# Full-chip fused layer: state row on TensorE in column groups, x first, block 0 in high and low parts, border work moved

**Profile.** How to read it: one execution, slowest core, us unless ns; L and a number is a source line. 1 busy time by engine, 2 the same in 40 slices (tenths; PEclk the granted TensorE clock), 3 DMA queues, 4 the chain that set the end, 5 groups by cost and what they waited for, 6 DMA issues and landing times.

```text
span 111.2 us, 1983 instructions; the slowest of 8 cores (110.1 to 111.2 us)
## 1 busy us (share of the span) xinstructions
PE 103.5 (93%) x634; PEld 89.1 (80%) x634; DVE 79.3 (71%) x279; ACT 66.6 (60%) x175; POOL 44.3 (40%) x113
## 2 busy tenths in 40 slices
PE   6999869999999999999999999997988999999890
PEld 6999658888688667888978987966867999999790
DVE  0198925896982689797679896886886778878261
ACT  4102032879960634888988878376477778788700
POOL 6514177778884303512305404143343431441200
PEclk9999999988888899999999999999999999999999
DMA  1989999999400000000000000000000000000112
GB/s 29 179 329 318 291 283 356 286 339 340 151 0 0 0 0 0 9 0 0 3 0 0 0 6 0 0 0 0 0 0 6 0 0 0 0 3 6 47 47 94
DMA packets 3998, 8.68 MB, mean 78 GB/s; under 512 B 586, under 2 KB 1108, under 8 KB 3732
## 3 DMA queue, kind: packets, MB, share of 16 engines
q1 hardware_dynamic: 3988, 8.56, 24.7%
HBM read 8.03 MB, written 0.52 MB: 77 GB/s over the span
## 4 chain that ended last, share of the span: by engine, by line
PE 63%; DVE 14%; ACT 10%; POOL 4%; DMA 4%; issue 2%; POOLq 0%; SPq 0%; DVEq 0%
PE XA L614 7%; PE T L543 6%; PE A L347 5%; PE BB L568 5%; PE A L359 4%; PE BB L572 4%; DMA vec<-vectors 4%; PE T L347 3%; POOL rstd L911 3%; PE A L463 3%; ACT NRM L721 3%; DVE X L1274 2%; DVE NRM L1048 2%; ACT SQ L791 2%; PE A L354 2%; PE XA L347 2%
## 5 line engine op out<-in xcount | busy, mean ns | idle before, releaser
L917 POOL TENSOR_TENSOR rstd<-ss,mhalf 128x1 f32<-128x1 f32 x24 | 14.9, 632 | 30.5 <-ACT SQ L791 30.5
L911 POOL TENSOR_TENSOR rstd<-ve,mhalf 128x1 f32<-128x1 f32 x16 | 9.2, 586 | 21.3 <-ACT NRM L721 16.1
L814 ACT ACTIVATE G<-T,vec,gam 128x256 f32<-128x256 f32 x24 | 12.2, 562 | 4.2 <-PE T L543 4.2
L721 ACT ACTIVATE NRM<-X,sbias 128x256 f32<-128x256 f32 x12 | 6.1, 508 | 8.7 <-DVE sbias L1030 8.5
L543 PE MATMUL T<-ident,NRM 128*128 128x128 f32 x48 | 9.4, 295 | 1.0 <-ACT NRM L799 0.7
L1017 DVE CAST GH<-G 128x256 fp32r<-128x256 f32 x20 | 5.9, 293 | 5.1 <-ACT G L814 4.8
L543 PEld LDWEIGHTS T<-ident,NRM 128*128 128x128 f32 x48 | 5.0, 141 | 4.4 <-ACT NRM L799 3.8
L614 PE MATMUL XA<-CT,BN 128*128 128x256 f32 x32 | 8.3, 411 | 0.0
L642 PE MATMUL T<-SQ 128*128 128x128 f32 x40 | 7.1, 360 | 1.0 <-DVE SQ L1318 1.0
L642 PEld LDWEIGHTS T<-SQ 128*128 128x128 f32 x40 | 6.9, 272 | 1.0 <-DVE SQ L1318 1.0
L568 PE MATMUL BB<-GH,W 128*128 128x256 f32 x48 | 7.7, 282 | 0.0
(11 more groups left out here) (261 smaller groups left out, 293.2 us busy)
## 6 DMA issues: line engine op xcount, KB each, us to landing
QI<-q SPq DMA_DIRECT2D x6, 256.0 KB, 14.1
WF<-scales SPq DMA_DIRECT2D x6, 256.0 KB, 14.1
BN<-lru_b SPq DMA_DIRECT2D x1, 1024.0 KB, 11.3
CT<-lru_c SPq DMA_DIRECT2D x1, 1024.0 KB, 13.2
X<-x SPq DMA_DIRECT2D x2, 256.0 KB, 5.4
WFOLD<-w_fold SPq DMA_DIRECT2D x1, 512.0 KB, 6.3
WGATE<-w_gates SPq DMA_DIRECT2D x1, 512.0 KB, 7.6
WP<-w_p SPq DMA_DIRECT2D x2, 256.0 KB, 7.9
```

What stands on the lines that cost most here:

```text
L721: act.activation(NRM[:, t], X[:, t], ACT.Square, scale=1.0 / math.sqrt(D), bias=sbias[:, t:t + 1], accum_out=ve[:, t:t + 1]).then_inc(ln_v ...
L814: act.activation(G[j][:, c], T[:, c, 0:PT], ACT.Gelu, scale=gam[:, b, c:c + 1], bias=col(V_BET + b, c)).then_inc(g_done, 1)
L911: pool.tensor_tensor(rstd[:, t:t + 1], ve[:, t:t + 1], mhalf[:], ALU.pow).then_inc(ln_rstd, 1)
L917: pool.tensor_tensor(rstd[:, t:t + 1], ss[:, t:t + 1], mhalf[:], ALU.pow).then_inc(ff_rstd, 1)
```

**Starting point.**

| what | value |
|---|---|
| time, median of 3 runs | 111.76 us (111.65 to 112.35) |
| profiled execution, its own time | 113.23 us |
| its span on the slowest core | 111.2 us (cores 110.1 to 111.2) |
| TensorE matmul busy | 103.5 us, 93% |
| TensorE weight loads busy | 89.1 us, 80% |
| VectorE busy | 79.3 us, 71% |
| ScalarE busy | 66.6 us, 60% |
| GpSimd busy | 44.3 us, 40% |
| HBM read | 8.03 MB, in the first 31 us or so |

**Reference program.**

```python
x = x + attn_a(layernorm(x))   # GELU branch times a gated linear recurrence along the sequence, then Wp3
x = x + ffn(layernorm(x))      # three blocks: h = h + linear(gelu(layernorm(linear(h))))
x = x + attn_b(layernorm(x))   # one step of a complex linear recurrence
x = x + ffn(layernorm(x))      # the same ffn weights again
# linear: w = q / 7.5 - 1, times a scale for each 16 inputs, plus bias, plus a LoRA product of rank 32
# attn_b: xn = lam * x_state + gamma * (B u);  y = 2 * Re(C xn) + D u
```

**Modification.** The list of the change:

- The vectors and the fold's weights become one transfer, behind the first pair of x. The warm-up falls from 20 to 15 matmuls. VectorE normalises x ahead of the work on the vectors, TensorE turns it ahead of the fold, and ScalarE, not VectorE, copies it.
- The scaling of BN moves from VectorE to ScalarE, between the gates.
- The state row is formed by TensorE in the prelude: state n is column 0 of a 32-column stationary tile whose other columns are zero, and four such tiles write four groups of 32 partitions of XB. ScalarE copies the result, and the matmul with ones sums it over partitions, now in the prelude too.
- Block 0 of the first pass uses high and low parts like the others, so its weights are split in the prelude and not at the border, and its activations are split as well.
- Half of the LRU fold moves behind the first half of the last projection. The transfer of weight 1 moves ahead of the bias rows and of CT.
- At the border the state row's work and the splits of weights 0 and 1 are gone, and the turns, copies and updates of the second pair are interleaved tile by tile.

```diff
-CENTRED_LATE = (2, 4)
+CENTRED_LATE = (0, 2, 4)
 CHAIN = (5, 0, 6, 0, 0, 0)
-WARM_UP = 20
+WARM_UP = 15
...
-            return (i - 2) % NLIN + 1
+            return i + 1
 
         def gn(use, b, j):
 
-            return NPAIR * (ffn(use, b) - 1) + j
+            return NPAIR * ffn(use, b) + j
...
             pair(0)
-            sy.dma_start(vec[:], vec_d).then_inc(ld["vec"], 16)
-            sy.dma_start(WFOLD[:], wfold_d).then_inc(ld["fold"], 16)
+            sy.dma_start(FOLDVEC[:], fold_vec_d).then_inc(ld["fold"], 16)
...
             ff_weight(0)
+            ff_weight(1)
             sy.wait_ge(rows_zero, 1)
             sy.dma_start(rows[0:NROW - 1], rows_d).then_inc(ld["rows"], 16)
             sy.dma_start(rows[LOW_ROW:LOW_ROW + NROW - 1], rows_d).then_inc(ld["rows"], 16)
             sy.dma_start(CT[:], c_d).then_inc(ld["c"], 16)
-            for i in range(1, NLIN):
+            for i in range(2, NLIN):
...
-                if (use, b) == (0, 0):
-                    for i in range(TPP):
-                        for k in range(KC):
-                            pe.wait_ge(n_hi, ln + KC * j + k + 1)
-                            ins = pe.matmul(out[i], H[j][:, k, i * P:(i + 1) * P], WF[0][:, k, :], start=False, stop=(k == KC - 1))
-                        ins.then_inc(a_mm, 1)
-                    return
-
                 def high_share(i, k):
...
+            def state_columns():
+
+                pe.wait_ge(state_done, 1)
+                pe.wait_ge(wf_done, 1)
+                for n in range(2 * SC):
+                    g = n % (P // RANK)
+                    ins = pe.matmul(XB[g * RANK:(g + 1) * RANK, 0, :], st[:, n, :], CT[:, n // SC, n % SC, :],
+                                    start=(n < P // RANK), stop=(n >= P // RANK), skip_group_check=True)
+                ins.then_inc(state_mm, 1)
+
             def state_row():
 
-                pe.wait_ge(x_done, NT + TPP)
                 pe.wait_ge(state_sum, 1)
                 pe.wait_ge(id_zero, 3)
-                pe.matmul(B[1][0:2 * LOW_ROW, 0:D], ones[:], st_out[:], start=True, stop=True).then_inc(lrow_mm, 1)
+                pe.matmul(XB[0:2 * LOW_ROW, 1, :], ones[:], st_out[:], start=True, stop=True).then_inc(lrow_mm, 1)
...
+            pe.wait_ge(consts, 1)
+            turn_norm(LN1, 0)
             fold_conv(0)
             fold_conv(1)
-            pe.wait_ge(consts, 1)
-            turn_norm(LN1, 0)
             fold_conv_bias()
             project2(0)
...
             fold_lru(0, 0)
-            fold_lru(0, 1)
             project3(0)
             lora(range(NLO, NLIN))
+            fold_lru(0, 1)
             project3(1)
+            state_columns()
             turn_norm(LN2, 0)
             fold_lru(1, 0)
+            state_row()
...
             feed_forward(0)
-            state_row()
             turn_norm(LN3, 0, (1,))
             for t in tiles(0):
                 lru(t)
-            turn_norm(LN3, 1)
+                turn_norm(LN3, 1, (t,))
             for t in tiles(1):
                 lru(t)
             turn_norm(LN4, 0)
...
+            def scale_b(n):
+                act.wait_ge(ld["b"], 16)
+                act.wait_ge(bfac_ready, 1)
+                for k in range(SC):
+                    ins = act.activation(BN[:, n, k], BN[:, n, k], ACT.Identity, scale=bfac[:, n, k:k + 1])
+                ins.then_inc(b_scaled, 1)
...
+            norm_copy(LN1, 0)
             act.wait_ge(fold_mm, KC)
             act.activation(WC[:], flat3(B[0]), ACT.Identity).then_inc(conv_copied, 1)
+            conv_out(0)
             norm_copy(LN1, 1)
-            conv_out(0)
             conv_out(1)
             act.wait_ge(logs_done, 1)
             act.activation(small[:, M_LMOD], logs[:, Z_NU], ACT.Exp, scale=-1.0).then_inc(lmod, 1)
             gate_tanh_a(0)
+            scale_b(0)
             gate_tanh_x(0)
             decay(0)
+            scale_b(1)
...
+            weight_high(0)
             ln_squares(LN2, 0)
             for i in COPIED[2:]:
                 lora_copy(i)
+            weight_high(1)
+            act.wait_ge(state_mm, 1)
+            act.activation(st_out[:], XB[:, 0, :], ACT.Identity).then_inc(state_sum, 1)
             for c in range(KC):
                 h_start_high(LN2, 0, c)
+            lru_row_high()
...
-            weight_high(0)
+            norm_copy(LN3, 1, (0,))
             ln_squares(LN4, 0, (0,))
-            norm_copy(LN3, 1)
+            norm_copy(LN3, 1, (1,))
             ln_squares(LN4, 0, (1,))
-            weight_high(1)
...
-            def state_rows():
-
-                dve.wait_ge(ld["c"], 16)
-                dve.wait_ge(state_done, 1)
-                yield from lts(st_out[:], CT[:, 0, 0], st[:, 0, 0:1])
-                parts = [(h, k) for h in range(2) for k in range(SC)]
-                for h, k in parts[1:-1]:
-                    yield from lstt(st_out[:], CT[:, h, k], st[:, h, k:k + 1], st_out[:], ALU.mult, ALU.add)
-                dve.scalar_tensor_tensor(out=st_out[:], in0=CT[:, 1, SC - 1], scalar=st[:, 1, SC - 1:SC], in1=st_out[:], op0=ALU.mult,
-                                         op1=ALU.add).then_inc(state_sum, 1)
...
+            dve.memset(st[:], 0.0).then_inc(st_zero, 1)
             dve.memset(quarter[:], 0.25)
             dve.memset(root_eps[:], math.sqrt(EPS))
-            dve.wait_ge(ld["vec"], 16)
+            ln_stats(LN1, 0)
+            ln_norms(LN1, 0)
+            dve.wait_ge(ld["fold"], 16)
             dve.tensor_scalar(gam[:], vec[:, V_GAM * KC:(V_GAM + NBLK) * KC].rearrange("p (v c) -> p v c", c=KC),
                               math.sqrt(D), None, ALU.mult).then_inc(gam_ready, 1)
             link(dve.tensor_scalar(hb[:], vec[:, V_BA * KC:(V_BX + 1) * KC].rearrange("p (v c) -> p v c", c=KC), 0.5, None,
                                    ALU.mult))
             dve.tensor_tensor(b13[:], vec[:, V_B1 * KC:(V_B1 + 1) * KC], vec[:, V_B3 * KC:(V_B3 + 1) * KC], ALU.add).then_inc(bias_sum, 1)
-            for _ in range(7):
+            beside(exp_chain, 4)
+            ln_stats(LN1, 1)
+            for _ in range(3):
                 beside(exp_chain, 1)
                 beside(decay_chain, 1)
-            ln_stats(LN1, 0)
-            beside(exp_chain, 2)
-            ln_norms(LN1, 0)
-            ln_stats(LN1, 1)
-            beside(exp_chain, 2)
-            for t in tiles(0):
-                dve.wait_ge(ln_turn, t + 1)
-                dve.tensor_copy(H[0][:, :, t * P:(t + 1) * P], norm_bank(LN1, t)).then_inc(n_hi, 1)
             ln_norms(LN1, 1)
             dve.wait_ge(bconv_mm, 1)
             dve.tensor_tensor(bconv[:], XB[:, 0, 0:KC], vec[:, V_CONVB * KC:(V_CONVB + 1) * KC], ALU.add).then_inc(bconv_done, 1)
-            for _ in range(NS):
+            for _ in range(7):
                 beside(exp_chain, 1)
                 beside(decay_chain, 1)
             dve.wait_ge(bconv_done, 1)
             conv_out(0)
+            for _ in range(NS):
+                beside(exp_chain, 1)
+                beside(decay_chain, 1)
             conv_out(1)
-            scale_b(0)
-            scale_b(1)
-            scale_weight(0)
             gated(0)
             decay_squared(0)
...
+            product(1, 0)
             scan(1, 1)
+            product(1, 1)
+            whole_weight(0)
+            scale_weight(3)
             add_to_x(a_tiles, (p3_mm, 0), 0, 0, (0,))
-            for c in range(KC):
-                product(1, c)
+            ln_stats(LN2, 0, (0,))
+            whole_weight(1)
             add_to_x(a_tiles, (p3_mm, 0), 0, 0, (1,))
-            ln_stats(LN2, 0)
-            scale_weight(2)
+            ln_stats(LN2, 0, (1,))
+            weight_low(0)
+            ln_norms(LN2, 0)
             add_to_x(a_tiles, (p3_mm, 0), 0, 1, (0,))
             ln_stats(LN2, 1, (0,))
-            ln_norms(LN2, 0)
+            weight_low(1)
             add_to_x(a_tiles, (p3_mm, 0), 0, 1, (1,))
             ln_stats(LN2, 1, (1,))
-            whole_weight(0)
-            whole_weight(1)
-            scale_weight(3)
+            h_start_low(0, 0)
+            lru_row()
             ln_norms(LN2, 1)
             whole_weight(2)
+            lru_weight()
+            h_start_low(0, 1)
             whole_weight(3)
...
+                n = NPAIR * b + j
+                if n < 3:
+                    weight_low(n + 2)
+                elif n == 4:
+                    weight_low(5)
+                if n in (0, 3):
+                    scale_weight(4 + n // 3)
+                if n in (1, 3):
+                    whole_weight(4 + n // 3)
...
             ffb_update(1)
-            lru_row()
             ln_norms(LN3, 1)
             lru_update(0)
             lru_update(1)
             ln_norms(LN4, 0, (0,))
-            weight_low(0)
+            lru_update(2)
             ln_norms(LN4, 0, (1,))
-            lru_update(2)
-            weight_low(1)
             lru_update(3)
-            h_start_low(0)
+            h_start_low(1, 0)
```

(90 more changed lines are left out.)

29 lines of the change are left out of this document (4 added, 25 removed).

**Outcome.** Change in run time: +5.7%.

The changed kernel takes 118.24 us, median of 4 runs (117.73 to 119.19), against 111.89 us for the kernel before: 1.0566 of its time, with a 95% interval of 1.0471 to 1.0662. It is slower by 5.7%, where 2% faster was forecast.

A forecast was written before the change was run, and what follows sets the result against it. Bounds: TensorE's work and start from 15.01 to 53.4 us, and the VectorE-ScalarE-GpSimd chain at the border, 72 to 84 us. Sum: 111.8 + 1.0 (first pass later) - 1.2 (block 0) - 2.0 (border) = 109.6 us, range 107.8 to 111.7.

The forecast's parts named there:

- The front: Start of the kernel: x turned first and the convolution's output ahead of the second copies, gates about 1.5 us earlier.
- ScalarE takes 3 us for the scaling of BN, and TensorE idles 2 us ahead of the last projection: Prelude: eight slices take ScalarE about 3 us (VectorE took 2.18); TensorE idles about 2 us before the last projection.
- In all, the first pass starts about 1 us later: Prelude in total, with the state row's added products and sum: the first feed-forward pass starts about 1 us later.
- The last projection starts 2 us sooner: Prelude: last projection about 2 us sooner, only because half of the fold (2.2 us) moved behind it.
- The column groups overlap: State row in the prelude: if its four column groups overlap, eight products take about 0.9 us, the sum 0.45.
- The strongest rival: Column groups not overlapping (2.6 us more) and VectorE's splitting delaying block 0 by 1 us: 113.2 us; no own chance.
- Four products save 1.2 us: Block 0, first pass: full-precision product 1.73 us, split form 1.43; four products save 1.2 us.
- The border saves 2 us: Between the feed-forward passes: less work on TensorE, ScalarE and VectorE, second pair's updates and copies sooner; 2 us saved.

**Why the prediction was wrong.**

The forecast was 109.6 us; the kernel took 118.24, 1.0566 of the kernel before. The main cause is that the change opens two holes in TensorE's work, with waits of 2.17 and 1.82 us, and that TensorE is granted about half its clock for some microseconds behind such a hole, in some of the cores, of which the slowest sets the time (there the granted clock averaged 0.60 and 0.54 over 8 us). Both holes come about through ScalarE, which works its list in order: it has the scaling of BN ahead of the Gelu that the last projection waits for, and it waits for feed-forward weights 4 and 5, which VectorE now finishes later. With these weights made as early as before and the scaling of BN back on VectorE, and everything else of the change kept, the kernel took 1.0104 of the kernel before. Taken at their ratios, these two account for 4.6 of the 5.7 points, with the reserve that the 5.7 were measured on another chip.

- **The front, forecast 1.5 us sooner: right.** The gates begin at 13.63 us instead of 15.01 on the slowest cores, and over all cores at 12.6 to 14.3 us instead of 14.4 to 15.0.
- **ScalarE takes 3 us for the scaling of BN, and TensorE idles 2 us ahead of the last projection: right.** The pieces take 1.70 and 1.71 us and the wait is 2.17 us.
- **"In all, the first pass starts about 1 us later": the first failed step.** The sum took every matmul at one speed, and it priced the hole at its own length only. On core 2, where the granted clock averaged 0.60 from 32 to 36 us and 0.54 from 36 to 40, the first matmuls of the pass start at 45.90 us, against 41.53 on that core before. Eight matmuls of zeros in the hole brought the kernel with early weights from 1.0423 to 1.0293 of the kernel before, with a clock of 0.997 or more in every core.
- **The last projection starts 2 us sooner, a term of the same step: right on this chip by luck, and mis-sized.** It was counted from a trace in which TensorE was granted only 0.81 for some 16 us of the prelude. On core 6 the projection starts at 31.13 us instead of 33.70 and the pass starts at 42.32 us against 42.41, better than forecast. But the kernel before was granted 0.81 there from 21 to 37 us, the changed kernel only from 27 to 32. Where neither kernel was granted less than full clock, the pass starts about 3 us later, not 1. With the prelude of the kernel before, the pass started at 39.4 to 40.1 us and the projection at 31.3 to 32.0. With the changed prelude and early weights, in the four cores without half clock, the pass started at 42.0 to 43.2 us and the projection at 31.0 to 32.2, so no sooner. With the scaling of BN back on VectorE the pass started at 39.5 to 41.7 us. So the scaling on ScalarE cost about 2 us even at full clock, and the rest of the new prelude about 1.
- **The column groups overlap: right.** Sixteen records took 1.07 us, forecast 0.9; the sum took 0.65, forecast 0.45. The strongest rival, that they would not overlap, did not come about.
- **"Four products save 1.2 us" in block 0: the second failed step, and the largest for every core.** On core 6 the stretch from the first matmuls of the pass to the turn that opens block 1 is 15.44 us (42.32 to 57.76), and it was 13.36 us (42.41 to 55.77): 2.1 us lost, and within 0.2 us the same on every core. Most of this is the new splitting. With the two causes put back the stretch still took 14.9 to 15.1 us, and with block 0 put back to whole weights as well it took 13.5. So the split adds about 1.5 us where a gain of 1.2 was forecast, and later weight 4 adds the other half us. TensorE waited 2.3 us in this stretch with the split (1.7 for the normalisation and 0.6 for HH, an activation that VectorE makes; slowest core), and 0.4 us without it. The forecast had this danger only in its rival, at 1 us. Over the whole kernel the split costs little, 1.0104 against 1.0059, since it gives 0.7 us back behind.
- **The later weights, which the sum does not have at all.** The diff also moves weights 4 and 5 to later places in VectorE's list. ScalarE, which takes their high parts in its own fixed order, then stands idle 1.44 and 1.28 us for them, and the normalisation behind waits too. TensorE's waits for it grew from 0.5 to 4.2 us on core 6, of which the split has its part. From the turn that opens block 1 to the one that opens block 2 that core took 9.66 us (57.76 to 67.42), and it was 8.29 (55.77 to 64.06): 1.4 us lost. Moving those weights late in the kernel before, with nothing else, cost 1.7% by the ratio (112.96 us against 110.95). There block 0 took its 13.4 us as before, and the same 1.4 us were lost between blocks 1 and 2, with 0.7 us of wait for weight 5 behind them.
- **The border saves 2 us: about right once the rest is out of the way, from a misread row.** From the turn that opens the last block of the first pass to the last update of x, core 0 took 44.27 us before (63.53 to 107.80). With the two causes put back it took 42.56 us (63.83 to 106.39), 1.7 us less; without the split as well it was 1.0 us less. In the changed kernel itself core 6 took 43.43 us (67.42 to 110.85) against 44.24 before, since 0.7 us of wait for weight 5 falls into this stretch. The forecast had TensorE idle for a third of the time from 72 to 84 us, but the trace has it busy for 10.64 of these 12 us.

The parts of core 6 add up: 0.1 us sooner at the start of the pass, 2.1 and 1.4 us lost in the two stretches, 0.8 us gained behind, 2.6 us in all (113.6 against 111.0). Core 2 ends another 3.6 us later (117.2), and it has lost these 3.6 us by the start of the pass (45.90 against 42.32), in the stretch in which it is granted half the clock. The lines for the stretch of block 0 on core 6, in the chain that ended last, before and after:

```profile
55.77 0.80 PE T L543 x4
```

```profile
57.76 0.81 PE T L531 x4
```

The first matmuls of the pass on core 3, both at full clock: the kernel before with only weights 4 and 5 late, whose prelude is that of the kernel before, and the changed kernel with them early:

```profile
39.53 0.50 PE L354 MATMUL A<-rows_s,sel 128*128 128x256 f32 x2
```

```profile
41.99 0.51 PE L355 MATMUL A<-rows_s,sel 128*128 128x256 f32 x2
```

These are the ends of the border's stretch in the same view (start us, us, what), for the kernel before and for the one with both put back, core 0:

```profile
63.53 0.78 PE T L543 x4
...
107.80 0.42 DVE X L1272
```

```profile
63.83 0.78 PE T L531 x4
...
106.39 0.42 DVE X L1256
```

The two causes gave 1.4 and 0.9 points alone and 4.6 together. The single gains are hardly larger than their noise, but the traces show a reason for the difference: either hole is enough for some core to run at half clock. With the scaling put back alone, none did so behind the first hole and seven did behind the second; with the weights put back alone, core 1 was granted 0.50 from 32 to 36 us. All cores kept their clock when both were put back, and when the weights were put back and the first hole was filled.

The half clock is the lower of two levels, 1.2 GHz against 2.4. The Trainium skill ("TensorE: Matmul & The Clock Gate", Part 1: The HAM clock gate) says that the array's clock is halved by default and that activity releases it. The traces agree in part: 0.50 behind a stretch in which TensorE was busy 1.83 of 4 us, 1.00 once those four microseconds were filled. But core 3 of the same execution was busy for the same 1.83 us and was still granted 1.00 behind them.

What stays open: the last 0.6% against the kernel before, the shares of the state row and of the new front, which were not run alone, and what the changed kernel would take on the chips of the experiments. Nor do the runs show why a given core falls behind a given hole and another does not.

**What to carry to other kernels.**

When a diff moves work in an engine's list, look up who waits for each piece and what stands behind that waiter in its own list: an engine that works in order hands a late weight on to everything behind it. Look up the granted clock of a stretch before you count from its times: a start read at 0.81 hid 2 us here. Price a hole in TensorE's work by more than its length, since it may be followed by some microseconds at half clock in some cores, and over eight cores the slowest decides. When two holes can each bring that, undoing one shows little; undo them together before judging either. A sum over the whole kernel can hide two parts of opposite sign, as the split of block 0 did with 1.5 us lost and 0.7 gained, so compare the stretches too.

**What the runs showed of the hardware.**

- Eight matmuls of zeros in idle time gained 1.3% where they kept TensorE's clock up.
- The same hole meets the cores differently: of eight cores in one execution three fell to about half clock behind the first hole, five behind the second, and one behind neither. A single core's trace would have shown another kernel.
- A third level appeared. On the chip of the first timing all cores of the kernel before were granted 0.81 for 15 to 17 us of the prelude, on core 5 from about 22 to 38 us. In the changed kernel only cores 4 to 7, one die, were granted 0.81, for about 5 us, from 26 or 27 to 32 us. On the two chips of the experiments the kernel before kept a mean clock of 0.994 or more in 19 of its 20 executions, with spans of 107.3 to 109.4 us. The Trainium skill ("TensorE: Matmul & The Clock Gate", Seeing it yourself) has a peak-current limit that grants a die 13/16 of the clock under dense matmuls on three or more of its cores. The 0.81 of the first chip agrees with it, and the other chips, with the same kernel, did not show it.
- Matmuls with a 32-column stationary tile in four column groups overlap: 16 records of 256 columns in 1.07 us, where 16 records on the whole array took 3.62 us in the same trace.
